# Block-sparse attention with a mixture-of-experts layer: first-stage order, place of the second token half's front, and the last item in halves

## The chip, the cores and the metric

The kernel runs on all eight cores of one Trainium2 chip, in two dies of four. Each core takes a quarter of the tokens' output and there is no traffic between cores. The time is that of the slowest core, in microseconds (us) of the device; matters of order below are those inside one core, with its five engines: TensorE (PE, with its weight loads, PEld), VectorE (DVE), ScalarE (ACT), GpSimd (POOL) and SyncE (SP, which only issues DMAs here).

## The reference, cut to what matters

```
Q, K, V = heads(X Wq' + bq), heads(X Wk' + bk), heads(X Wv' + bv)      # 4 x 2048 x 256, 16 heads of 16
Qh, Kh, Vh = means of Q, K, V over blocks of 32 tokens                 # 64 blocks
low = Qh Kh' / 4 ;  rm = row maxima of low ;  norm = low - rm (+5000 on the diagonal band)
thresh = 256th largest of norm, per head                               # the search
exact softmax sums over the block pairs with norm >= thresh, block means for all others
x = layernorm(X + attention)
probs = softmax(x router + bias) ; top 2 of 16, normalised
routed = w[15] * x + sum over 15 experts of w[e] * down_e( silu(x gate_e) * (x up_e) )
shared = down( silu(causal conv of 3 taps over x) * (x shared_up) )
out = layernorm(x + shared + routed)
```

A core computes 1024 tokens (half a sequence) of the output: keys and values for all 2048 tokens of its sequence, queries for its own 1024.

## The kernel before, in words

The program is three functions that run one after another, and within each every engine has its own list of instructions in an order written out by hand; engines wait for each other on semaphores only. An engine never passes over an instruction whose wait is not met.

`prepare` (profiled from 0 to about 93 us). SP loads X transposed (`xt`, in five pieces into the room of `gu_w`), ScalarE's queue loads `wq`, `wk`, `bias_qk` and `small` (L271 to L273). DVE adds up the tokens of each block (`xsum`, L345 and L349). PE makes the exact keys and queries in 24 products (`product(m)`, L470; two for one tile of 128 features by 512 tokens, each of 32-bit operands), sixteen of them for the keys. In between it makes, from `xsum`, the block means of Q and K (L512) and of V (`block_values`, L491), and `low` (L524). The constants on L166 say where: products 0 and 1 go ahead of the means, 2 to 5 behind them, 6 and 7 behind `low`. ScalarE copies the means out (L284), DVE spreads them by head (`qbd`, L357), PE multiplies (L524), and DVE takes the row maxima (L379) and `norm`. Then comes the search: DVE counts 33 times how many values reach a threshold (L391), PE adds the counts over partitions (L593), and the next threshold follows. PE fills its time between counts with the rest of the products and of the values.

`attend` (to about 447 us): for each of 16 heads, maxima on DVE of scores from PE, then exponentials on ScalarE and products with the values on PE.

`ffn` (to the end): two halves of 512 tokens (`chunk(0)`, `chunk(1)`), each with 16 items: 15 experts and, as item 15, the shared layer. Numbered through, items are 0 to 31. For one item PE does `up` (12 products of 512 columns; 24 for the shared layer), ScalarE the SiLU (`sg`, L1404), DVE the product `hh` (L1558), ScalarE its high half `h_hi` (`h_first`, L1390), POOL the low half `h_lo` (L1342), PE `down` (12 products, L1729 to L1731, into one of two `yd` buffers), and DVE adds `yd`, weighted, into `ysum` (`add_y`, four instructions, L1566). PE runs `up(e)` and then `down(e-2)`. ScalarE does `h_first(e-1)` behind the SiLU of item e.

Within the items of the first half stands the front of the second: layernorm sums on DVE (`front_a`, L1459, at item 3), the root on ScalarE (`front_ln`, at item 4), the normalised tokens on DVE (`front_b`, L1440, at item 5), their transposition on PE (after `down` at item 8), and the router's part. The shared layer's weights are split into a high and a low half by ScalarE and POOL (`split_shared`): four rows of 256 columns at item 4, the fifth at item 6. After the last item DVE does the second half's layernorm and SP stores 512 tokens (L1312).

Of the kernel before, what the change touches and what calls it, by code (L numbers as in the profile page):

```python
# [23 lines left out]
P = 128  # L24
# [62 lines left out]
def prepare(nc, t, scr, keep):  # L87

    with ExitStack() as ctx:
# [49 lines left out]
        w_in, wv_in, small_in, search_in = sem("w_in"), sem("wv_in"), sem("small_in"), sem("search_in")  # L139
# [26 lines left out]
        EARLY, AFTER_MEANS, BEFORE_SEARCH = 2, 6, 8  # L166
# [5 lines left out]
        with nc.Block() as block:  # L172
# [296 lines left out]
            def _(pe):  # L469
# [50 lines left out]
                block_values()  # L520
# [8 lines left out]

                own_maxima()  # L530
# [695 lines left out]
def ffn(nc, t, att, xh, hmv, hflag, identity, out, gu_w, down_w, xin):  # L1226
# [5 lines left out]
    with ExitStack() as ctx:  # L1232
# [11 lines left out]
        SHARED_GU_AT, SHARED_DOWN_AT = 4, 6  # L1244
# [42 lines left out]
        y_ready = sem("y_ready")  # L1287
        router_in, shared_in = sem("router_in"), sem("shared_in")
# [9 lines left out]
        FRONT = 18  # L1298
        routed, haloed = yd[:, 1, 0, 0:TJ * HEADS], yd[:, 1, 2, 0:HALVES * HALO].rearrange("p (a t) -> p a t", t=HALO)
        FINISH = 2  # L1300

        SHARED_PARTS = (slice(0, TAPS + 1), slice(TAPS + 1, TAPS + 2))

        with nc.Block() as block:
            @block.sync
            def _(sp):
                def tokens(ap, ch):
                    return ap[ds(ch * CHUNK, CHUNK)].rearrange("(j p) d -> p j d", p=P)

# [9 lines left out]
                for ch in range(QCH):  # L1319
                    store(ch, ch % 2)  # L1320

                for s in range(QCH):
                    sp.wait_ge(y_out[s], 16)

            @block.gpsimd
            def _(pool):
# [3 lines left out]
                def split_shared(i):  # L1330

                    pool.wait_ge(shared_hi_ready, i + 1)
                    part = SHARED_PARTS[i]
                    nc.gpsimd.tensor_tensor(sh_lo[:, part], sh_w[:, part], sh_hi[:, part], ALU.subtract).then_inc(shared_lo_ready, 1)

                for n in range(QCH * ITEMS):
                    if n == SHARED_GU_AT:
                        split_shared(0)
                    if n == SHARED_DOWN_AT:
                        split_shared(1)  # L1340
                    pool.wait_ge(h_hi_ready, n + 1)
                    nc.gpsimd.tensor_tensor(h_lo[:, n % HRING], hh[:, n % ITEMS % 2], h_hi[:, n % HRING], ALU.subtract).then_inc(h_lo_ready, 1)  # L1342

            @block.scalar
            def _(act):
# [31 lines left out]
                def split_shared(i):  # L1377
# [3 lines left out]
                    part = SHARED_PARTS[i]  # L1381
# [519 lines left out]
```

## Time and profile before

| What | us |
|---|---|
| Median of 3 timed runs (607.49 to 607.98) | 607.86 |
| The profiled execution's own time | 605.47 |
| Its span on the slowest core, 7 (the cores: 601.2 to 603.7) | 603.7 |
| Busy PE / DVE / ACT / POOL on that core | 545.8 / 487.2 / 381.4 / 215.7 |

The span runs from a core's first instruction to its last, and 1.8 us of the execution's time lie outside it. "Busy" says that an instruction was in the engine, and PE's spans overlap and are modelled at their ends. A row of the timeline gives the start, the duration, the engine, the line, the operation and its operands, and in brackets how long the engine had been idle before it and what released it. A row of the table of stretches gives the window and its length, then busy time and number of instructions of PE, PEld, DVE, ACT and POOL, then the granted clock of TensorE as a share of its higher level, the busy share of the DMA engines, and GB/s.

### The profile page before, as it was taken

To read this page: it belongs to the slowest core of one execution; us is meant where nothing else is said; L and a number is where in the kernel's file an instruction comes from. 1 tells how busy PE (TensorE), PEld (TensorE's weight loads), DVE (VectorE), ACT (ScalarE), POOL (GpSimd) and SP (SyncE) were. 2 spreads that over 40 slices of the span, in tenths; PEclk is the share of its full clock that TensorE was granted. 3 is DMA by queue.
4 is the path that set the end of the run, shared out by engine and by line. 5 is a ranking of instruction groups with operands and counts; after the bars stand their busy time and mean duration, and the time that the engine had idled before them with its cause. 6 is when DMAs were issued, how large, how long until landed. Compare 5 with 4: busy or idle time off the path is not lost. (4 is left out here: it accounts for less than half of the span.)

```text
span 603.7 us, 12226 instructions; the slowest of 8 cores (601.2 to 603.7 us)
## 1 busy us (share of the span) xinstructions
PE 545.8 (90%) x4579; PEld 216.1 (36%) x4579; DVE 487.2 (81%) x838; ACT 381.4 (63%) x733; POOL 215.7 (36%) x284
## 2 busy tenths in 40 slices
PE   1966767899999999999999999999969899999993
PEld 0622432122233232323232323233325466556652
DVE  2388787999999999999999999995336976786545
ACT  1443110079999999999999999999764544242223
POOL 8063340201523553255424542355301332233321
PEclk9999996579999999999999999999988999999998
DMA  8332941044477547854686558651110000001001
GB/s 219 98 123 70 128 48 61 4 62 71 87 112 124 82 89 105 128 90 88 104 135 97 100 93 133 99 95 33 36 46 1 2 2 0 1 2 36 0 1 35
DMA packets 35297, 42.88 MB, mean 71 GB/s; under 512 B 8291, under 2 KB 25829, under 8 KB 35238
## 3 DMA queue, kind: packets, MB, share of 16 engines
q1 hardware_dynamic: 34598, 41.46, 38.0%
q10 hardware_dynamic: 640, 0.64, 0.5%
q8 instruction: 36, 0.59, 0.5%
q14 instruction: 23, 0.19, 0.1%
HBM read 33.02 MB, written 6.56 MB: 66 GB/s over the span
## 5 line engine op out<-in xcount | busy, mean ns | idle before, releaser
L952 DVE TENSOR_REDUCE mx<-s 128x1 f32<-128x1024 f32 x256 | 296.8, 1217 | 10.3 <-PE s L1087 8.8
L929 ACT ACTIVATE pt<-s 128x512 f32<-128x512 f32 x512 | 272.7, 600 | 27.1 <-PE s L1103 24.4
L1087 PE MATMUL s<-ka,qa 64*128 64x512 f16 x512 | 169.3, 407 | 5.7 <-DVE mx L952 2.9
L1127 PE MATMUL acc<-pt,v 128*32 128x256 f32 x2048 | 164.3, 393 | 0.9
L1103 PE MATMUL s<-qa,ka 64*128 64x512 f16 x512 | 160.8, 386 | 0.8 <-issue 0.5
L1127 PEld LDWEIGHTS acc<-pt,v 128*32 128x32 f32 x2048 | 40.9, 108 | 100.4 <-ACT pt L929 64.6
L1342 POOL TENSOR_TENSOR h_lo<-hh,h_hi 128x512 f16<-128x512 f32 x32 | 37.0, 1158 | 105.0 <-ACT h_hi L1390 105.0
L1692 PE MATMUL gu<-x_hi,gu_w 128*128 128x512 f16 x232 | 73.6, 378 | 0.8 <-DVE hh L1558 0.8
L1103 PEld LDWEIGHTS s<-qa,ka 64*128 64x128 f16 x512 | 35.4, 93 | 103.6 <-ACT pt L929 79.0
L1404 ACT ACTIVATE sg<-gu 128x512 f32<-128x512 f32 x32 | 19.1, 596 | 78.2 <-PE gu L1692 74.7
L840 POOL TENSOR_TENSOR mb<-mfull,down 128x8 f16<-128x8 f32 x16 | 3.5, 221 | 158.7 <-DVE mfull L956 158.7
L1558 DVE TENSOR_TENSOR hh<-sg,gu 128x512 f32<-128x512 f32 x32 | 21.9, 685 | 38.8 <-issue 30.6
L1566 DVE SCALAR_TENSOR_TENSOR ysum<-yd,comb,ysum 128x256 f32<-128x256 f32 x120 | 49.7, 476 | 1.1 <-PE yd L1731 1.0
L1087 PEld LDWEIGHTS s<-ka,qa 64*128 64x128 f16 x512 | 34.5, 94 | 29.3 <-DVE mx L952 24.3
L1692 PE MATMUL gu<-x_lo,gu_w 128*128 128x512 f16 x116 | 43.9, 379 | 0.0
L1729 PE MATMUL yd<-down_w,h_hi 128*128 128x256 f16 x120 | 32.7, 273 | 3.5 <-POOL h_lo L1342 1.9
L1731 PE MATMUL yd<-down_w,h_lo 128*128 128x256 f16 x120 | 32.7, 273 | 0.0
L1730 PE MATMUL yd<-down_w,h_hi 128*128 128x256 f16 x120 | 32.7, 273 | 0.0
L1692 PEld LDWEIGHTS gu<-x_hi,gu_w 128*128 128x128 f16 x232 | 22.6, 98 | 25.6 <-DVE hh L1558 1.1
L480 PE MATMUL ps_qk<-gu_w,wk 128*128 128x512 f32 x32 | 19.4, 721 | 13.0 <-DMA bias_qk<-in_bias_qk 13.0
L853 POOL TENSOR_TENSOR em<-em,sh 128x512 f16<-128x512 f16 x16 | 18.5, 1159 | 29.9 <-ACT sh L903 29.9
L391 DVE TENSOR_SCALAR_CACHE_REDUCE maskb<-norm,st 128x512 f16<-128x512 f32 x33 | 24.6, 746 | 1.2
(266 smaller groups left out, 603.8 us busy)
## 6 DMA issues: line engine op xcount, KB each, us to landing
qa<-s_q SPq DMA_DIRECT2D x96, 128.0 KB, 4.4
ka<-s_k SPq DMA_DIRECT2D x96, 64.0 KB, 4.7
qa<-em SPq DMA_DIRECT2D x134, 16.0 KB, 1.8
s_k<-parts SPq DMA_DIRECT2D x8, 256.0 KB, 2.2
s_wide<-em SPq DMA_DIRECT2D x15, 128.0 KB, 5.7
qa<-s_wide SPq DMA_DIRECT2D x30, 64.0 KB, 4.4
gu_w<-in_gate SPq DMA_DIRECT2D x15, 128.0 KB, 4.7
gu_w<-in_up SPq DMA_DIRECT2D x15, 128.0 KB, 4.5
```

The costliest lines, as they stand in the source:

```text
L391: nc.vector.tensor_scalar(maskb[:], norm[:], v, 0.0, ALU.is_ge, ALU.add, accum_out=CNT).then_inc(counted, 1)
L929: nc.scalar.activation(pt[:, tile % PTS], s2[:, entry % RINGS], ACT.Exp, scale=1.0 / SCORE_UNIT).then_inc(s2_free, 1)
L952: nc.vector.reduce_max(mx[:, h % TINY, tq, half:half + 1], s1[:, entry % 2].rearrange("p a k -> p (a k)"), AX_X).then_inc(s1_free, 1)
L1087: mm = nc.tensor.matmul(s1[:, entry % 2, w % 2], qa[0:ROWS, h % 2, kc, tq * P:(tq + 1) * P], ka[0:ROWS, h % 2, kc * CHUNK:(kc + 1) * CHUNK ...
L1103: nc.tensor.matmul(s2[:, entry % RINGS], ka[ROWS:P, h % 2, k * P:(k + 1) * P], qa[ROWS:P, h % 2, k // 4, c * CHUNK:(c + 1) * CHUNK], start ...
L1127: last = nc.tensor.matmul(acc[i * VW:(i + 1) * VW, h % 2], v[:, h, k], probs, start=(k == 0), stop=(k == KT - 1))
L1342: nc.gpsimd.tensor_tensor(h_lo[:, n % HRING], hh[:, n % ITEMS % 2], h_hi[:, n % HRING], ALU.subtract).then_inc(h_lo_ready, 1)
L1566: last = nc.vector.scalar_tensor_tensor(ysum[:, s, j], yd[:, e % 2, j], weight, ysum[:, s, j], ALU.mult, ALU.add)
L1692: last = nc.tensor.matmul(dst, w, x[:, s, a, c0:c0 + CHUNK], start=(i == 0), stop=(i == len(passes) - 1))
L1729: nc.tensor.matmul(yd[:, e % 2, j], h_hi[:, n % HRING, cols], hi, start=True, stop=False)
L1730: nc.tensor.matmul(yd[:, e % 2, j], h_hi[:, n % HRING, cols], lo, start=False, stop=False)
L1731: last = nc.tensor.matmul(yd[:, e % 2, j], h_lo[:, n % HRING, cols], hi, start=False, stop=True)
```

## The change

In `prepare`, ScalarE's queue loads `wk` first and signals it on a semaphore of its own; `bias_qk` and `wq` follow. PE waits for `wk` alone before its first products, does products 0 to 5, waits for the other two loads, makes the means, does products 6 and 7, then `low`, and `block_values` only behind `low`.

In `ffn`, the second half's front stands at items 5 (`front_a`), 6 (root) and 7 (`front_b`); the shared weights are split in five pieces of 256 columns at items 5, 7, 9, 11 and 13. Near the end ScalarE does `h_first(29)` ahead of the SiLU of item 30, and `h_first(30)` ahead of that of item 31; PE does `down(29)` ahead of `up(31)`. Item 31 and what follows it goes in two halves: SiLU, `hh`, `h_hi` and `h_lo` by columns 0 to 255 and 256 to 511, `down`, `add_y`, statistics, root, normalisation and store by two token tiles each.

```diff
-        EARLY, AFTER_MEANS, BEFORE_SEARCH = 2, 6, 8
+        EARLY, AFTER_MEANS, BEFORE_SEARCH = 6, 8, 8
@@ prepare, scalar
-                for dst, src in ((wq, t["wq"]), (wk, t["wk"]), (bias_qk, t["bias_qk"])):
+                act.dma_start(wk[:], t["wk"]).then_inc(wk_in, 16)
+                for dst, src in ((bias_qk, t["bias_qk"]), (wq, t["wq"])):
                     act.dma_start(dst[:], src).then_inc(w_in, 16)
...
-                act.wait_ge(w_in, 16 * 3)
+                act.wait_ge(w_in, 16 * 2)
@@ prepare, tensor
-                pe.wait_ge(w_in, 16 * 3)
+                pe.wait_ge(wk_in, 16)
                 for m in range(EARLY):
                     product(m)
+                pe.wait_ge(w_in, 16 * 2)
...
                 pe.wait_ge(means_copied, 1)
-                block_values()
                 pe.wait_ge(qbd_ready, 1)
...
+                block_values()
                 own_maxima()
@@ ffn
-        SHARED_GU_AT, SHARED_DOWN_AT = 4, 6
+        SHARED_AT = (5, 7, 9, 11, 13)
+        TAKE_AT, VARIANCE_ROOT_AT, NORMALISE_AT = 5, 6, 7
@@ ffn, sync
+                def store_half(i):
+                    sp.wait_ge(end_y, i + 1)
+                    js = slice(i * HALF_J, (i + 1) * HALF_J)
+                    sp.dma_start(tokens(out, QCH - 1)[:, js], y[:, (QCH - 1) % 2, js]).then_inc(y_out[(QCH - 1) % 2], 16)
@@ ffn, gpsimd
-                for n in range(QCH * ITEMS):
-                    if n == SHARED_GU_AT:
-                        split_shared(0)
-                    if n == SHARED_DOWN_AT:
-                        split_shared(1)
+                for n in range(LAST):
+                    if n in SHARED_AT:
+                        split_shared(SHARED_AT.index(n))
                     pool.wait_ge(h_hi_ready, n + 1)
...
+                for i in range(2):
+                    pool.wait_ge(end_hi, i + 1)
+                    part = slice(i * D, (i + 1) * D)
+                    nc.gpsimd.tensor_tensor(h_lo[:, LAST % HRING, part], hh[:, LAST % 2, part], h_hi[:, LAST % HRING, part],
+                                            ALU.subtract).then_inc(end_lo, 1)
@@ ffn, scalar
+                        ahead = not nxt and e >= ITEMS - 2
+                        if ahead:
+                            h_first(ch * ITEMS + e - 1)
                         act.wait_ge(gu_ready, ch * RING + p + 1)
...
+                        if not nxt and e == ITEMS - 1:
+                            end_item(p)
+                            continue
...
-                        if ch or e:
+                        if (ch or e) and not ahead:
                             h_first(ch * ITEMS + e - 1)
...
-                        if nxt and e == 4:
+                        if nxt and e == VARIANCE_ROOT_AT:
                             front_ln(ch + 1, 1 - s)
@@ ffn, vector
+                        if not nxt and e == ITEMS - 1:
+                            add_y(ch, ITEMS - 3)
+                            end_h_parts(p)
+                            continue
...
-                            if e == 3:
+                            if e == TAKE_AT:
                                 front_a(ch + 1, 1 - s, base)
-                            if e == 5:
+                            if e == NORMALISE_AT:
                                 front_b(ch + 1, 1 - s, base)
...
-                for e in (ITEMS - 2, ITEMS - 1):
-                    add_y(QCH - 1, e)
-                finish_variance(QCH - 1)
-                finish(QCH - 1)
+                add_y(QCH - 1, ITEMS - 2)
+                end_add_y()
+                end_variance()
+                end_normalise()
@@ ffn, tensor
-                        if ch or e >= 2:
+                        if (ch or e >= 2) and (nxt or e < ITEMS - 1):
                             down(*divmod(ch * ITEMS + e - 2, ITEMS))
+                        if not nxt and e == ITEMS - 2:
+                            down(ch, ITEMS - 3)
...
                 down(QCH - 1, ITEMS - 2)
-                down(QCH - 1, ITEMS - 1)
+                end_down()
```

PE at the start of the program, before; L480 is a key product, L512 the means, L491 the block values, L524 `low`, L501 the row maxima spread by token:

```order
L480 MATMUL ps_qk<-gu_w,wk 128x512 [waits xt_in0,w_in]
L480 MATMUL ps_qk<-gu_w,wk 128x512
L512 MATMUL ps_m<-xsum,wq 128x64 [waits blocks_summed]
L512 MATMUL ps_m<-xsum,wq 128x64 x3
L512 MATMUL ps_m<-xsum,wk 128x64 x4
L480 MATMUL ps_qk<-gu_w,wk 128x512 [waits xt_in0]
L480 MATMUL ps_qk<-gu_w,wk 128x512
L480 MATMUL ps_qk<-gu_w,wk 128x512 [waits xt_in1]
L480 MATMUL ps_qk<-gu_w,wk 128x512
L491 MATMUL ps_m<-wv,xsum 64x256 [waits wv_in,means_copied]
L491 MATMUL ps_m<-wv,xsum 64x256 x3
L524 MATMUL ps_m<-means,qbd 64x64 [waits qbd_ready]
```

The same place of PE in the changed program (L481 products, L514 means, L525 `low`, L492 block values):

```order
L481 MATMUL ps_qk<-gu_w,wk 128x512 [waits xt_in0,wk_in]
L481 MATMUL ps_qk<-gu_w,wk 128x512
L481 MATMUL ps_qk<-gu_w,wk 128x512 [waits xt_in0]
L481 MATMUL ps_qk<-gu_w,wk 128x512
L481 MATMUL ps_qk<-gu_w,wk 128x512 [waits xt_in1]
L481 MATMUL ps_qk<-gu_w,wk 128x512
L514 MATMUL ps_m<-xsum,wq 128x64 [waits blocks_summed,w_in]
L514 MATMUL ps_m<-xsum,wq 128x64 x3
L514 MATMUL ps_m<-xsum,wk 128x64 x4
L481 MATMUL ps_qk<-gu_w,wk 128x512 [waits xt_in1]
L481 MATMUL ps_qk<-gu_w,wk 128x512
L525 MATMUL ps_m<-means,qbd 64x64 [waits qbd_ready,means_copied]
```

Four products went from behind the means to ahead of them, two from behind `low` to ahead of it, and the block values from ahead of `low` to behind it.

DVE in items 3 to 5 of the first half, before; L1558 is `hh`, L1566 `add_y`, L1459 to L1453 `front_a`:

```order
L1566 SCALAR_TENSOR_TENSOR ysum<-yd,comb,ysum 128x256 [waits yd_ready,yd_free]
L1566 SCALAR_TENSOR_TENSOR ysum<-yd,comb,ysum 128x256 x3
L1459 TENSOR_TENSOR xin<-xin,att 128x4x16 [waits yd_free]
L1448 BN_STATS stats<-xin 128x6 [waits seq]
L1448 BN_STATS stats<-xin 128x6 x3
L1451 MEMSET carrier 128x1 [waits seq]
L1453 BN_AGGR mv<-stats 128x2 x4
L1558 TENSOR_TENSOR hh<-sg,gu 128x512 [waits h_lo_ready,silu_done]
```

From the same addition on in the changed program (L1594 is `hh`, L1602 `add_y`, L1495 to L1489 `front_a`):

```order
L1602 SCALAR_TENSOR_TENSOR ysum<-yd,comb,ysum 128x256 [waits yd_ready,yd_free]
L1602 SCALAR_TENSOR_TENSOR ysum<-yd,comb,ysum 128x256 x3
L1594 TENSOR_TENSOR hh<-sg,gu 128x512 [waits h_lo_ready,silu_done,yd_free]
L1602 SCALAR_TENSOR_TENSOR ysum<-yd,comb,ysum 128x256 [waits yd_ready]
L1602 SCALAR_TENSOR_TENSOR ysum<-yd,comb,ysum 128x256 x3
L1594 TENSOR_TENSOR hh<-sg,gu 128x512 [waits h_lo_ready,silu_done,yd_free]
L1602 SCALAR_TENSOR_TENSOR ysum<-yd,comb,ysum 128x256 [waits yd_ready]
L1602 SCALAR_TENSOR_TENSOR ysum<-yd,comb,ysum 128x256 x3
L1495 TENSOR_TENSOR xin<-xin,att 128x4x16 [waits yd_free]
L1484 BN_STATS stats<-xin 128x6 [waits seq]
```

`front_a` moved behind two more pairs of `hh` and `add_y`.

ScalarE at the end of the program, before; L1404 is the SiLU, L1390 `h_hi`, L1355 the root:

```order
L1404 ACTIVATE sg<-gu 128x512 [waits h_ready,gu_ready]
L1390 ACTIVATE h_hi<-hh 128x512 [waits yd_ready,h_ready]
L1404 ACTIVATE sg<-gu 128x512 [waits h_ready,gu_ready]
L1390 ACTIVATE h_hi<-hh 128x512 [waits yd_ready,h_ready] x2
L1350 ACT_TABLE_LOAD
L1350 ACTIVATE idle<-eps 128x1
L1355 ACTIVATE std<-mv,eps 128x4 [waits var2]
```

The same end in the changed program (L1443 the SiLU, L1404 `h_hi`, L1416 and L1421 the halves of item 31, L1429 the halves of the root):

```order
L1443 ACTIVATE sg<-gu 128x512 [waits h_ready,gu_ready]
L1404 ACTIVATE h_hi<-hh 128x512 [waits yd_ready,h_ready]
L1416 ACTIVATE sg<-gu 128x256 [waits h_ready,gu_ready]
L1416 ACTIVATE sg<-gu 128x256
L1421 ACTIVATE h_hi<-hh 128x256 [waits end_h,yd_ready]
L1421 ACTIVATE h_hi<-hh 128x256 [waits end_h]
L1365 ACT_TABLE_LOAD
L1365 ACTIVATE idle<-eps 128x1
L1429 ACTIVATE std<-mv,eps 128x2 [waits end_var] x2
```

The `h_hi` of item 30 stood behind the SiLU of item 31 and now stands ahead of it.

## Rows read from the trace of the kernel before

**Rows 1.** Table of stretches, core 7: from the first count to the masks.

```profile
29.25:90.41 61.16, 42.97 (x181) 20.59 (x180) 50.86 (x189) 18.98 (x35) 27.62 (x32) 0.97 0.46 91
```

**Rows 2.** Timeline of the first stage, core 7: start, duration, engine, line, operands.

```profile
0.73 0.42 ACTq L272 DMA_DIRECT2D wq<-in_wq  x1
...
13.01 3.78 PE L480 MATMUL ps_qk<-gu_w,wk 128*128 128x512 f32 x4 [13.01 <-DMA bias_qk<-in_bias_qk]
...
14.30 1.41 DVE L349 TENSOR_REDUCE xsum<-gu_w 128x16 f32<-128x512 f32 x2 [1.52 <-DMA gu_w<-in_xt]
...
18.19 1.92 PE L512 MATMUL ps_m<-xsum,wk 128*128 128x64 f32 x8
...
19.89 4.85 PE L480 MATMUL ps_qk<-gu_w,wk 128*128 128x512 f32 x8
...
21.10 1.94 DVE L357 TENSOR_TENSOR qbd<-means,small 128x512 f32<-128x512 f32 x2 [5.40 <-ACT means L284]
...
25.59 1.11 PE L524 MATMUL ps_m<-means,qbd 128*64 128x64 f32 x32
...
26.73 0.69 DVE L379 TENSOR_REDUCE rm<-ps_m 128x8 f32<-128x512 f32 x1 [3.48 <-PE ps_m L524]
```

**Rows 3.** DMA issues: operands, queue, count, KB each, median us from issue to landing.

```profile
out<-y SPq DMA_DIRECT2D x2, 512.0 KB, 3.0
...
wq<-in_wq ACTq DMA_DIRECT2D x1, 256.0 KB, 6.9
...
s_lowm<-down_w SPq DMA_DIRECT2D x1, 256.0 KB, 2.0
```

**Rows 4.** Timeline of the same stage on core 1.

```profile
core 1 of [0, 1, 2, 3, 4, 5, 6, 7], span 601.2 us
...
12.52 3.78 PE L480 MATMUL ps_qk<-gu_w,wk 128*128 128x512 f32 x4 [12.52 <-DMA bias_qk<-in_bias_qk]
...
18.00 3.65 PE L480 MATMUL ps_qk<-gu_w,wk 128*128 128x512 f32 x8
...
23.65 0.69 DVE L379 TENSOR_REDUCE rm<-ps_m 128x8 f32<-128x512 f32 x1 [2.31 <-PE ps_m L524]
```

**Rows 5.** Timeline around the two places of the layernorm fronts, core 7.

```profile
447.32 0.23 DVE L1459 TENSOR_TENSOR xin<-xin,att 128x64 f32<-128x64 f32 x1 [0.72 <-PEq L744]
...
475.56 2.13 POOL L1334 TENSOR_TENSOR sh_lo<-sh_w,sh_hi 128x1024 f16<-128x1024 f32 x1 [0.73 <-ACT sh_w L1383]
...
475.67 2.09 DVE L1459 TENSOR_TENSOR xin<-xin,att 128x64 f32<-128x64 f32 x1
...
480.25 0.39 PE L1692 MATMUL gu<-x_hi,gu_w 128*128 128x512 f16 x1 [0.79 <-DVE hh L1558]
...
483.76 0.28 PE L1729 MATMUL yd<-down_w,h_hi 128*128 128x256 f16 x1 [0.74 <-POOL h_lo L1342]
...
484.92 1.95 DVE L1440 TENSOR_SCALAR x<-xin,mv,rstd 128x256 f32<-128x256 f32 x4
```

**Rows 6.** Chain of waits at the end: start, duration, what.

```profile
580.18 2.59 PE gu L1692 x12
...
584.08 5.20 PE gu L1692 x24
```

**Rows 7.** Timeline of the end, core 7.

```profile
590.50 2.27 POOL L1342 TENSOR_TENSOR h_lo<-hh,h_hi 128x512 f16<-128x512 f32 x2 [5.35 <-ACT h_hi L1390]
...
591.71 0.28 PE L1729 MATMUL yd<-down_w,h_hi 128*128 128x256 f16 x1 [1.13 <-POOL h_lo L1342]
...
593.30 1.66 DVE L1566 SCALAR_TENSOR_TENSOR ysum<-yd,comb,ysum 128x256 f32<-128x256 f32 x4 [1.02 <-PE yd L1731]
...
600.26 0.39 SPq L1312 DMA_DIRECT2D out<-y  x1
```

**Rows 8.** Table of stretches, core 7: the start of attention.

```profile
94.00:125.00 31.00, 26.98 (x70) 4.12 (x74) 29.43 (x26) 3.97 (x8) 4.68 (x10) 0.50 0.09 26
125.00:130.00 5.00, 5.00 (x44) 1.02 (x44) 3.81 (x5) 2.80 (x6) 0.00 (x0) 0.69 1.03 134
```

More of the change, by code:

```diff
@@ L1287, in ffn @@
         y_ready = sem("y_ready")
+        end_silu, end_h, end_hi, end_lo, end_yd, end_added, end_stats, end_var, end_std, end_rec, end_y = (
+            sem(n) for n in ("end_silu", "end_h", "end_hi", "end_lo", "end_yd", "end_added", "end_stats", "end_var", "end_std", "end_rec", "end_y"))
         router_in, shared_in = sem("router_in"), sem("shared_in")
@@ L1396, in front_exp, with end_item, end_roots @@
                     preload(ACT.Silu)
+                def end_item(p):
+                    for i in range(2):
+                        part = slice(i * D, (i + 1) * D)
+                        nc.scalar.activation(sg[:, LAST % 2, part], gu[:, p % 2, 0, part], ACT.Silu, scale=1.0 / W_UNIT).then_inc(end_silu, 1)
+                    act.wait_ge(yd_ready, LAST - HRING + 1 + 2)
+                    for i in range(2):
+                        part = slice(i * D, (i + 1) * D)
+                        act.wait_ge(end_h, i + 1)
+                        nc.scalar.activation(h_hi[:, LAST % HRING, part], hh[:, LAST % 2, part], ACT.Copy).then_inc(end_hi, 1)
+                def end_roots():
+                    preload(ACT.Sqrt)
+                    for i in range(2):
+                        js = slice(i * HALF_J, (i + 1) * HALF_J)
+                        act.wait_ge(end_var, i + 1)
+                        nc.scalar.activation(std[:, 1, js], mv[:, 1, js, 1], ACT.Sqrt, bias=eps[:, 0:1]).then_inc(end_std, 1)
                 def chunk(ch, s, nxt):
@@ L1410, in chunk @@
                             root(mv[:, 1, :, 1], var2, std2, ch, 1)
[L1411 to L1415 removed]
+                        if ch == 0 and e in SHARED_AT:
+                            split_shared(SHARED_AT.index(e))
+                        if nxt and e == VARIANCE_ROOT_AT:
                             front_ln(ch + 1, 1 - s)
@@ L1426, in _ @@
                     chunk(ch, ch % 2, ch < QCH - 1)
-                h_first(QCH * ITEMS - 1)
-                root(mv[:, 1, :, 1], var2, std2, QCH, 1)
+                end_roots()
             @block.vector
@@ L1713, in up, with end_down @@
                     last.then_inc(gu_ready, 1)
+                def end_down():
+                    hi, lo = sh_hi[:, TAPS + 1], sh_lo[:, TAPS + 1]
+                    pe.wait_ge(yd_free, LAST + 1)
+                    for i in range(2):
+                        pe.wait_ge(end_lo, i + 1)
+                        for j in range(i * HALF_J, (i + 1) * HALF_J):
+                            cols = slice(j * P, (j + 1) * P)
+                            nc.tensor.matmul(yd[:, LAST % 2, j], h_hi[:, LAST % HRING, cols], hi, start=True, stop=False)
+                            nc.tensor.matmul(yd[:, LAST % 2, j], h_hi[:, LAST % HRING, cols], lo, start=False, stop=False)
+                            last = nc.tensor.matmul(yd[:, LAST % 2, j], h_lo[:, LAST % HRING, cols], hi, start=False, stop=True)
+                        last.then_inc(end_yd, 1)
                 def down(ch, e):
```

62 lines of the change are left out of this document (47 added, 15 removed).

## The prediction

> **What bounds the kernel now.** I read first the spans of the cores, then the busy time in the stretch of the search, then the timeline of the first stage on the slowest core and on a faster one, then the timeline of the experts' front, then the chain of waits at the end.
>
> The search is a chain on DVE: of 61.16 us from the first count to the masks, DVE is busy 50.86, and what it lacks is short waits for PE's sums over partitions [rows 1]. Nothing in it can start before the row maxima at 26.73, so whatever makes these earlier moves the search and all behind it. What ends last ahead of them is PE's own order: the spread means `qbd` are ready at 21.10 + 1.94 = 23.04, but `low` starts only at 25.59, since four products and the block values stand ahead of it on PE [rows 2]. Ahead of that, PE begins at 13.01, when the last of three loads lands, though the first landed 6.9 us after its issue at 0.73, at 7.63 [rows 2, 3]. And it begins slowly: four passes take 3.78 us, 0.94 each, the pace of 1.2 GHz, against 3.65 for eight (0.46) at 18.00 on core 1 [rows 2, 4]. On core 7 eight passes from 19.89 still take 4.85, so the faster pace comes there only some 9 us after the first product; on core 1 it is there by 18.00, at most 5.5 us after 12.52. So core 1 has its row maxima at 23.65, 3.08 us ahead of core 7, and its span is 2.5 us shorter (601.2 against 603.7) [rows 4]: 0.81 of a gain here reaches the end.
>
> In the experts PE sets the pace, one item each 584.08 - 580.18 = 3.90 us [rows 6], and idles at two places that the change touches: 0.79 us until DVE's `hh`, late because `front_a` stands ahead of it, and 0.74 until POOL's `h_lo` [rows 5]. At the end PE idles 1.13 us until POOL's `h_lo` of item 30, which begins at 590.50 since ScalarE's `h_hi` for it stands behind the SiLU of item 31; from 593.30 to the store at 600.26 DVE is never idle long [rows 7].
>
> **The first stage.** `wk` takes the place of `wq` in the queue: PE can begin at 7.63. Twelve passes (six products) now come before the means. If the pace rises 4.5 us after the first, as on core 1, 4.8 passes are done by 12.1 at 0.94, and the other 7.2 at 0.46 take 3.3: done at 15.4. The block sums are complete at 14.30 + 1.41 = 15.71 as now (no byte is added ahead of them), and `wq` and the bias, now behind `wk`, have landed by then, since all three had landed by 13.01 [rows 2]. The means then start at 15.75. At the fast pace they take 18.00 - (12.52 + 3.78) = 1.7 on core 1 [rows 4]; I take 1.9: 17.65. From the end of the means to `qbd` it is 23.04 - (18.19 + 1.92) = 2.93 now [rows 2], on ScalarE and DVE, so 20.6; products 6 and 7 lie beside it (four passes, 1.8, done at 19.5). `low` takes 1.11 [rows 2] and DVE starts at 21.8 instead of 26.73: 4.9 earlier. The block values, behind `low`, lie beside DVE's maxima and `norm`, and their copy stands on ScalarE where it stood; if that cover were gone they would cost about a microsecond. Of 4.9, 0.81 reach the end: **4.0**.
>
> The bounds. If the pace rises 9.1 us after the first product, as on core 7, 9.7 passes are done by 16.7, the rest at 17.8, the means at 19.7, `qbd` at 22.6, row maxima at 23.8: 2.9 earlier, 2.4 at the end. If it does not rise in time at all, twelve passes end at 18.9, the means (3.3 on core 7, from 16.79 to 20.11) at 22.2, four passes at 26.0, `low` at 27.1 or later: nothing gained, 0.4 or somewhat more lost. I take the value nearest to core 1, because all twelve passes now stand in one block with nothing between them, whereas on core 7 the means' small products came between.
>
> **The experts' front.** `front_a` is four kinds of instruction, moved with its DVE waits from item 3 to item 5; the root, with both its table loads, from item 4 to 6 on ScalarE; `front_b` from 5 to 7. Items 3 and 4 are those in which DVE is late anyway, with two additions in one item. In the new place it follows a caught-up DVE. The two idle times, 1.53 together, go; up to 1.9 if PE's modelled ends hide some. What becomes late next is `front_b`: PE wants its tokens for the transposition behind `down` of item 8. From the end of `up` at item 7 to there PE has 3.90 + 1.31 = 5.2 us of work (1.31 = 3.90 - 2.59 for a `down` [rows 6]). DVE has to do `hh` (0.7, as for the 128x512 operand at 26.73 [rows 2]), an addition (1.66 [rows 7]) and `front_b` (1.95 with POOL at work, and its reciprocal [rows 5]), with a SiLU of about the same 0.7 ahead: 5.0 to 5.2. So 0 to 0.5 comes back. The shared weights' pieces cost the same columns in more instructions, on two engines with idle time. I take **1.6** (0.9 to 1.9).
>
> The add in `front_a` took 2.09 us beside POOL's 2.13 us split, against 0.23 alone [rows 5]. The Trainium skill ("SBUF — State Buffer", "SBUF: two separate sides") says that the port pair which VectorE and GpSimd share is an exclusive lock, so a two-input DVE instruction waits out a whole GpSimd one; the row agrees, and by that rule alone the split by pieces caps such a wait at one short instruction, with the same sum.
>
> **The end.** `down(29)` goes ahead of `up(31)`, so `up(31)` ends 1.31 later, at 590.6; `down(30)`, whose input is ready by then, follows at once and ends at 591.9, against 591.71 + 1.31 = 593.0 now [rows 6, 7]. DVE's addition for item 30 starts 1.1 earlier. Item 31 in halves must be there when that addition ends, at 593.9: half a SiLU, `hh`, `h_hi` at about 0.4 each, POOL's half of 1.14 (2.27 for two [rows 7]), half a `down` 0.65, and hand-overs: about 593.6. So DVE has no new gap. Its column work stays; I charge 0.2 for seven more waits. The last store is issued 0.9 earlier, and carries 256 KB: such a store lands in 2.0 us, one of 512 KB in 3.0 [rows 3], so 0 to 1.0 more. I take **1.6** (0.5 to 2.0).
>
> The Trainium skill ("DMA: Bandwidth & Descriptors", "Anatomy of one DMA") gives a transfer a fixed part of about 2.0 us beside its bytes, which speaks against halving: by its figures a half saves an estimated 0.6 us, and the end would bring 1.5 instead of 1.6. Rows 3 give up to 1.0.
>
> **The sum.** 4.0 + 1.6 + 1.6 = 7.2. The profiled execution took 605.47 us; so 598.3. The runs' median is 607.86, 2.39 above that, and I carry this over: 600.7.
>
> **The rivals.**
> 1. *The clock is late.* PE's pace rises as late as on core 7, or falls again while PE waits for the block sums. For: seen on core 7, and one slow core of eight sets the time. Against: one unbroken block of products. 2.4 instead of 4.0: 602.3.
> 2. *The front's wait moves to the transposition.* DVE reaches `front_b` late and PE waits there what it waited before. For: 5.0 to 5.2 against 5.2 us is no margin. Against: DVE is not behind at item 6. Front at zero: 602.3.
> 3. *The start is hidden.* Attention waits for operand loads, not the search. For: these loads pass through memory. Against: core 1's shorter span. Only front and end count: 604.7.
> 4. *Slower.* In attention's first 31 us TensorE runs at 0.50 of its clock, DVE being busy 29.43 of them, and rises only as PE fills up, 0.69 from 125 to 130 [rows 8]. If, after an earlier start, the rise came later, PE, then fully busy, would lose 0.5 us per us. From 14.4 us later on this eats the whole gain; at 20 us later the kernel takes 610.7. Against: core 1 started 3 us earlier and kept 2.5.
>
> **How the numbers follow.** Forecast 0.70, rivals 0.14, 0.07, 0.05 and 0.04. The likeliest gives 600.7. All upper ends together (4.9 + 1.9 + 2.0) give 599.1; all lower ones without rivals (2.4 + 0.9 + 0.5) give 604.1. I take 599.0 to 603.7, which holds rivals 1 and 2 too. A difference of 0.2% (1.2 us) is about what a measurement can tell here: faster 0.96, within it 0.01, slower 0.03.
>
> **What would show it.** First PE product near 7.7; row maxima near 21.8 on every core, the cores' spans within about 1 us of each other; first maxima of attention about 4 us earlier. No idle time of PE at items 6 and 7 of the first half, under 0.5 us ahead of the transposition. `down(30)` directly behind `up(31)`; the last store 0.9 us nearer to `up(31)`'s former end. Wrong if the products end after 16.7, if PE waits more than 0.5 us at the transposition, or if DVE gets a gap between the additions of items 30 and 31.

## The result and the profile after

The changed kernel takes 602.77 us (median of 20 runs, 599.16 to 643.66), the kernel before 606.46 (20 runs, 604.67 to 642.87). The ratio is 0.9931 with an interval of 0.9912 to 0.9949, about 4.2 us less (3.1 to 5.3); runs in which one die was disturbed are left out of it, not out of the medians. The forecast was 600.7 and a gain of 7.2. The profiled execution took 602.48 us, its longest span 600.7 on core 0.

The cores no longer end together. Mean granted clock by core:

```profile
core 0: 600.7 us, clock 0.949
core 1: 599.8 us, clock 0.949
...
core 4: 592.9 us, clock 0.956
```

Before, the spans were 601.2 to 603.7. Core 4 is 10.8 us shorter than the slowest core was, core 0 only 3.0. Two things set the cores apart, one in the first stage and one in the experts. First the timeline of the first stage on core 4:

```profile
5.85 8.16 PE L481 MATMUL ps_qk<-gu_w,wk 128*128 128x512 f32 x12 [5.85 <-DMA wk<-in_wk]
...
14.01 1.08 PE L514 MATMUL ps_m<-xsum,wq 128*128 128x64 f32 x8
...
15.82 1.94 PE L481 MATMUL ps_qk<-gu_w,wk 128*128 128x512 f32 x4
...
16.98 1.92 DVE L358 TENSOR_TENSOR qbd<-means,small 128x512 f32<-128x512 f32 x2 [3.11 <-ACT means L285]
...
19.04 1.15 PE L525 MATMUL ps_m<-means,qbd 128*64 128x64 f32 x32 [1.29 <-DVE qbd L358]
...
20.23 0.69 DVE L380 TENSOR_REDUCE rm<-ps_m 128x8 f32<-128x512 f32 x1 [1.12 <-PE ps_m L525]
```

and on core 6:

```profile
14.83 1.39 DVE L350 TENSOR_REDUCE xsum<-gu_w 128x16 f32<-128x512 f32 x2 [0.93 <-DMA gu_w<-in_xt]
...
16.36 1.08 PE L514 MATMUL ps_m<-xsum,wq 128*128 128x64 f32 x8 [2.12 <-DVE xsum L350]
...
18.75 3.03 PE L481 MATMUL ps_qk<-gu_w,wk 128*128 128x512 f32 x4
...
23.23 0.69 DVE L380 TENSOR_REDUCE rm<-ps_m 128x8 f32<-128x512 f32 x1 [1.12 <-PE ps_m L525]
```

These answer to [rows 2, 4]. PE starts when `wk` lands, at 5.85 and 7.00 instead of 13.01. On core 4 the twelve passes end just as the block sums are ready, and everything behind them runs at the fast pace: `low` now waits for `qbd`, no longer for PE's own order. On core 6 the last pieces of `x` land later (its block sums end at 16.22, core 4's at 13.86), PE waits 2.12 for the block sums, and the two products behind the means take 0.76 a pass again instead of 0.48. DVE takes the row maxima at 20.2 to 23.2 over the eight cores.

The second thing, in the table of stretches (PE, PEld, DVE, ACT, POOL busy, then the granted clock), core 0 and then core 4:

```profile
468.00:480.00 12.00, 10.67 (x55) 5.75 (x54) 9.85 (x25) 3.10 (x7) 2.94 (x3) 0.81 0.01 3
...
468.00:480.00 12.00, 12.00 (x77) 7.28 (x75) 9.33 (x28) 6.77 (x13) 2.95 (x3) 1.00 0.00 1
```

and in the chain of waits of core 0:

```profile
476.55 3.15 PE gu L1775 x12
...
485.31 2.59 PE gu L1775 x12
```

On cores 0 and 1 alone TensorE is granted 0.81 of its clock in two stretches of the experts, about 466 to 483 and 545 to 560. An item's twelve passes take 3.15 there instead of 2.59. From DVE's first addition of the experts (the one that opens the first half's front, at 447.32 in [rows 5]) to the end of the span it is 152.5 to 153.4 on cores 2 to 7 (156.3 to 156.7 before), but 157.4 and 157.7 on cores 0 and 1.

The front, core 4, PE's waits from 455 to 575 and the timeline:

```profile
PE yd L1825 <- DVE ysum L1602: 1.6, 1, 1.6
PE gu L1775 <- DVE hh L1594: 0.2, 1, 0.2
```

```profile
473.30 0.67 POOL L1346 TENSOR_TENSOR sh_lo<-sh_w,sh_hi 128x256 f16<-128x256 f32 x1
474.00 0.22 DVE L1495 TENSOR_TENSOR xin<-xin,att 128x64 f32<-128x64 f32 x1
...
482.30 1.38 DVE L1476 TENSOR_SCALAR x<-xin,mv,rstd 128x256 f32<-128x256 f32 x4
```

Of the waits 0.79 and 0.74 [rows 5] 0.2 is left; the wait of 1.6 for the first `ysum` was there before and was not touched. The addition takes 0.22 (2.09 before) and the normalisation 1.38 (1.95).

The end on core 0, the chain and then the timeline:

```profile
584.59 5.20 PE gu L1775 x24
```

```profile
591.13 1.66 DVE L1602 SCALAR_TENSOR_TENSOR ysum<-yd,comb,ysum 128x256 f32<-128x256 f32 x4
591.34 1.29 POOL L1356 TENSOR_TENSOR h_lo<-hh,h_hi 128x256 f16<-128x256 f32 x2 [6.06 <-ACT h_hi L1421]
...
592.16 0.27 PE L1806 MATMUL yd<-sh_hi,h_hi 128*128 128x256 f16 x1 [1.06 <-POOL h_lo L1356]
...
593.09 1.42 DVE L1627 SCALAR_TENSOR_TENSOR ysum<-yd,ysum 128x256 f32<-128x256 f32 x4 [0.30 <-PE yd L1808]
...
598.06 0.37 SPq L1319 DMA_DIRECT2D out<-y  x1
```

Counted from the end of `up(31)` (589.79 here, 589.28 in [rows 6]) and with the 1.31 of the `down(29)` that now lies ahead of it taken off: the addition of item 30 starts 1.37 earlier than in [rows 7], that of item 31 ends 1.11 earlier (at 594.51; before, it ended at 596.42), the last store is issued 1.40 earlier, and from there to the end of the span it is 2.64 instead of 3.44. Together 2.20.

### The profile page after: what moved, and what is told of

It is laid out like the page before. It is cut to its first block and busy times, and to the rows that moved or that the text cites. A ratio compares the mean times of both kernels' runs of the same rounds, so it can differ in the third digit from the quotient of the medians.

```text
span 600.7 us, 12240 instructions; the slowest of 8 cores (592.9 to 600.7 us)
## 1 busy us (share of the span) xinstructions
PE 550.3 (92%) x4579; PEld 216.3 (36%) x4579; DVE 486.1 (81%) x839; ACT 380.7 (63%) x740; POOL 216.2 (36%) x288
## 5 line engine op out<-in xcount | busy, mean ns | idle before, releaser
L1775 PE MATMUL gu<-x_hi,gu_w 128*128 128x512 f16 x232 | 76.2, 390 | 0.0
L1443 ACT ACTIVATE sg<-gu 128x512 f32<-128x512 f32 x31 | 18.5, 596 | 76.8 <-PE gu L1775 73.3
L1594 DVE TENSOR_TENSOR hh<-sg,gu 128x512 f32<-128x512 f32 x31 | 21.3, 686 | 38.0 <-issue 30.3
L1602 DVE SCALAR_TENSOR_TENSOR ysum<-yd,comb,ysum 128x256 f32<-128x256 f32 x120 | 49.7, 477 | 1.3 <-PE yd L1827 1.1
L1775 PE MATMUL gu<-x_lo,gu_w 128*128 128x512 f16 x116 | 45.3, 390 | 0.0
L1825 PE MATMUL yd<-down_w,h_hi 128*128 128x256 f16 x120 | 33.5, 280 | 1.3 <-DVE ysum L1602 1.3
L1826 PE MATMUL yd<-down_w,h_hi 128*128 128x256 f16 x120 | 33.6, 280 | 0.0
L1775 PEld LDWEIGHTS gu<-x_hi,gu_w 128*128 128x128 f16 x232 | 23.2, 100 | 26.0 <-issue 6.1
L481 PE MATMUL ps_qk<-gu_w,wk 128*128 128x512 f32 x32 | 19.7, 738 | 7.4 <-DMA wk<-in_wk 7.4
L392 DVE TENSOR_SCALAR_CACHE_REDUCE maskb<-norm,st 128x512 f16<-128x512 f32 x33 | 24.6, 746 | 1.2
(282 smaller groups left out, 603.7 us busy)
```

Source lines behind the costliest of these rows:

```text
L392: nc.vector.tensor_scalar(maskb[:], norm[:], v, 0.0, ALU.is_ge, ALU.add, accum_out=CNT).then_inc(counted, 1)
L1602: last = nc.vector.scalar_tensor_tensor(ysum[:, s, j], yd[:, e % 2, j], weight, ysum[:, s, j], ALU.mult, ALU.add)
L1775: last = nc.tensor.matmul(dst, w, x[:, s, a, c0:c0 + CHUNK], start=(i == 0), stop=(i == len(passes) - 1))
L1825: nc.tensor.matmul(yd[:, e % 2, j], h_hi[:, n % HRING, cols], hi, start=True, stop=False)
L1826: nc.tensor.matmul(yd[:, e % 2, j], h_hi[:, n % HRING, cols], lo, start=False, stop=False)
```

## The experiments

My theory was that each part gives its own and the parts add up, and that the 0.81 belongs to the chip or the moment (A). The rival was that work without gaps brings it, so that the parts together give less than apart (B). The kernels ran in three groups, each on one chip with the kernel before beside it (medians 605.8, 604.7 and 605.5). Marks of their profiles, in us: the start of the row maxima on DVE, counted from the span's start, and the time from the first addition of the experts to the end:

| Kernel | Ratio, interval | Row maxima: mean of the cores (range) | First addition of the experts to the end, mean |
|---|---|---|---|
| before, first profile | | 25.4 (23.6 to 26.7) | 156.5 |
| before again | 1.0008 (0.9987 to 1.003) | 24.0 (22.3 to 27.5) | 156.6 |
| first stage alone | 0.9962 (0.9946 to 0.9979) | 22.4 (21.0 to 23.5) | 156.4 |
| front alone | 0.999 (0.997 to 1.0009) | 24.5 (22.8 to 28.6) | 155.1 |
| end alone | 0.9955 (0.9938 to 0.9972) | 25.1 (22.8 to 27.6) | 154.2 |
| whole change again | 0.9897 (0.987 to 0.9923) | 21.4 (20.4 to 22.3) | 153.0 |
| eight products first | 0.9931 (0.9906 to 0.9957) | 22.6 (21.5 to 23.8) | 152.5 |
| front and end | 0.9942 (0.992 to 0.9964) | 24.0 (23.1 to 25.7) | 153.1 |
| first stage and end | 0.9927 (0.99 to 0.9954) | 21.6 (21.0 to 22.0) | 154.3 |
| `wk` first, old order | 0.9963 (0.9949 to 0.9978) | 26.6 (25.4 to 28.4) | 153.0 |
| new order, old loads | 0.9953 (0.9934 to 0.9972) | 26.2 (25.4 to 27.2) | 152.6 |
| block values in the old place | 0.9927 (0.9897 to 0.9956) | 22.6 (21.2 to 25.5) | 152.8 |
| end in one piece | 0.9958 (0.9941 to 0.9975) | 22.2 (20.9 to 24.1) | 156.2 |

**The parts alone.** The kernel before, unchanged, to see what a difference must exceed:

> The kernel before, unchanged, as a control. Theory A (the 0.81 clock in the experts comes to this chip's die 0 with any order of the work): its records show stretches at about 0.81 between the experts' start and end on some cores too, the spans of cores 0 and 1 are 2 to 8 us above those of cores 4 to 7 (601 to 604). Theory B (the change itself brings the 0.81 clock, by taking out the idle times of TensorE): no such stretch here, all spans 601 to 604. Ratio to itself 1.000 in both.

It came out at 1.0008. Then each part put into the kernel before. The first stage:

```diff
-        EARLY, AFTER_MEANS, BEFORE_SEARCH = 2, 6, 8
+        EARLY, AFTER_MEANS, BEFORE_SEARCH = 6, 8, 8
...
+                act.dma_start(wk[:], t["wk"]).then_inc(wk_in, 16)
+                for dst, src in ((bias_qk, t["bias_qk"]), (wq, t["wq"])):
...
-                block_values()
                 pe.wait_ge(qbd_ready, 1)
...
+                block_values()
                 own_maxima()
...
```

> The first stage of the change alone. Theory A (its gain is there, 4 us or more on an undisturbed core): row maxima at 20 to 23 us on every core, the front of the experts starting 3 to 6 us earlier than before on cores 4, 5 and 7, and a ratio of 0.993 to 0.995. Rival (the slowest core decides, and on one core of eight the clock falls again while TensorE waits for the block sums): row maxima as above, but the latest core's experts start only 2 us earlier, ratio 0.996 to 0.998. Theory B of the 0.81 clock expects none of it here, since the experts are as before.

The front and the five pieces:

```diff
-        SHARED_GU_AT, SHARED_DOWN_AT = 4, 6
+        SHARED_AT = (5, 7, 9, 11, 13)
+        TAKE_AT, VARIANCE_ROOT_AT, NORMALISE_AT = 5, 6, 7
...
```

> The later front and the split of the shared weights in five alone. Theory A: the two idle times of TensorE at items 6 and 7 (0.79 and 0.74 us) go, under 0.5 us comes at the transposition, 1.6 to 1.9 us less between the experts' start and the end on an undisturbed core, ratio 0.997. Theory B (the unbroken work brings the 0.81 clock): stretches at 0.81 here and none in the kernel before; ratio 1.000 to 1.005.

The end in two halves:

```diff
+                        if not nxt and e == ITEMS - 2:
+                            down(ch, ITEMS - 3)
...
-                down(QCH - 1, ITEMS - 1)
+                end_down()
...
```

> The last item and the finish in two halves alone. Theory A: the last store is issued 0.9 us or more nearer to the end of the last item's first products and the end comes 1.6 to 2.0 us earlier on every core; ratio 0.997. Rival (splitting costs as much as it gives: more waits, two stores): 0 to 0.5 us, ratio 0.999 to 1.000. The two idle times at items 6 and 7 stay.

The first stage gave 2.3 us (0.0038 of 605.8), the end 2.7, both beyond their intervals; the front 0.6, inside its own. In the table the front is plainer: 156.5 falls to 155.1. The ratio of the first stage is the one that its rival gave, not theory A's; in its profile PE idles 2.32 ahead of the means on core 7, whose row maxima come 8.1 behind the start of the means, against 0.76 and 6.2 on core 1. None of these profiles shows 0.81 in the experts.

**The parts together.** The whole change once more, with no edit of it:

> The whole change, once more, on the same chip as its parts. Theory A (each part gives its own, the parts add up, and the granted clock of 0.81 seen on cores 0 and 1 of the first profile of this kernel belongs to that run or chip): by the parts run alone 0.9962 - 1 - 0.001 - 0.0045, a ratio near 0.991 (about 600 us beside 605.5), mean granted clock of each core near 0.955, no stretch at 0.81 between 128 and 590 us. Theory B (the work without gaps brings the clock down): cores 0 and 1 again at a mean clock of 0.950 or less in most executions, a ratio near 0.993 to 0.995, and stretches at 0.81 in the experts' products.

Front and end without the first stage:

```diff
-        EARLY, AFTER_MEANS, BEFORE_SEARCH = 6, 8, 8
+        EARLY, AFTER_MEANS, BEFORE_SEARCH = 2, 6, 8
...
-                act.dma_start(wk[:], t["wk"]).then_inc(wk_in, 16)
-                for dst, src in ((bias_qk, t["bias_qk"]), (wq, t["wq"])):
+                for dst, src in ((wq, t["wq"]), (wk, t["wk"]), (bias_qk, t["bias_qk"])):
...
+                block_values()
                 pe.wait_ge(qbd_ready, 1)
...
```

> The first stage as before, the experts' second front and the end as changed. Alone they gave 1.5 and 2.3 us between the start of the experts and the end of the span. Theory A: 3.8 us together, 152.7 from the first addition of the experts to the end, ratio near 0.994, mean clocks near 0.957 on all cores. Theory B (PE without gaps in the experts is what lowers the clock): cores 0 and 1 show 0.81 in the experts' products here too, 157 there, and the ratio is 0.997 to 1.000.

First stage and end without the front:

```diff
-        SHARED_AT = (5, 7, 9, 11, 13)
-        TAKE_AT, VARIANCE_ROOT_AT, NORMALISE_AT = 5, 6, 7
+        SHARED_AT = (4, 6)
+        TAKE_AT, VARIANCE_ROOT_AT, NORMALISE_AT = 3, 4, 5
...
```

> The changed first stage and end, the experts' second front and shared split as before. Theory A: 2.7 us at the start and 2.3 at the end for each core, ratio 0.992 to 0.994, mean clocks near 0.955. Theory B: if the gaps of 0.79 and 0.74 us in the experts keep the clock up, no core shows 0.81 here and cores 0 and 1 are no slower than the others, while the whole change shows it in the same call; if the earlier start is what brings it, cores 0 and 1 are below 0.950 here too and the ratio is 0.995 or more.

The whole change now gave 0.9897, 6.2 us, and its cores lie close together again:

```profile
core 3: 596.2 us, clock 0.948
...
core 6: 594.8 us, clock 0.953
```

Those are the longest and the shortest of the eight spans. No stretch of four us between 460 and 584 is granted less than 0.98 on any core, here or in any other of the twelve profiles. So the same instructions run without it, and B falls as a property of the kernel. From the differences inside this group the first stage is worth 2.7 (0.9942 to 0.9897), the front 1.8 (0.9927 to 0.9897; 1.3 by the table), and the end 2.2 (by the table: 156.5 to 153.0 is 3.5, less the 1.3 of the front). Each ratio's interval is some 1.5 us wide to either side, so the differences of ratios are rough. The steadier measure is the mean of the eight cores' spans over all the runs that a ratio is made from: alone, the first stage takes 1.9 off it (601.8 to 599.9), the front 1.3 and the end 2.4, and the whole change takes off 5.5 (601.33 to 595.85). The parts add up. Whether 0.81 came from the chip of the first comparison or from something else at that time no run here tells, and it stays open.

**What in the first stage does it.** The load of `wk` first, with the old order of products:

```diff
-        EARLY, AFTER_MEANS, BEFORE_SEARCH = 6, 8, 8
+        EARLY, AFTER_MEANS, BEFORE_SEARCH = 2, 6, 8
...
+                block_values()
                 pe.wait_ge(qbd_ready, 1)
...
-                block_values()
                 own_maxima()
```

> The changed kernel with the first stage's products and block values in the old order (two products ahead of the block means, four behind, two behind the block sums' products, block values ahead), the load of wk first as in the change. If the load is what brings the start forward, row maxima stay near the changed kernel's 21.5 (mean of the cores) and the ratio is within 0.002 of 0.9897. If the order does, they go back to 24 and the ratio to 0.994, that of the kernel with the first stage as before.

The new order, with the old loads:

```diff
-                act.dma_start(wk[:], t["wk"]).then_inc(wk_in, 16)
-                for dst, src in ((bias_qk, t["bias_qk"]), (wq, t["wq"])):
+                for dst, src in ((wq, t["wq"]), (wk, t["wk"]), (bias_qk, t["bias_qk"])):
...
-                pe.wait_ge(wk_in, 16)
+                pe.wait_ge(w_in, 16 * 3)
                 for m in range(EARLY):
                     product(m)
-                pe.wait_ge(w_in, 16 * 2)
```

> The changed kernel with the loads in the old order (wq, wk, the bias; the first product waits for all three). If the order of the products brings the start forward by itself, the six products start 1 to 2 later but end before 17, and row maxima come at 22 to 23, ratio 0.990 to 0.992. If the load is needed, the six products now end at 17 to 18, behind the block sums, and row maxima come at 24 or later, ratio 0.994 or more.

Neither works alone: row maxima at 26.6 and 26.2, later even than before (24.0 to 25.4). PE of core 0 in the first of the two:

```profile
8.40 3.78 PE L481 MATMUL ps_qk<-gu_w,wk 128*128 128x512 f32 x4 [8.40 <-DMA wk<-in_wk]
15.60 1.94 PE L514 MATMUL ps_m<-xsum,wq 128*128 128x64 f32 x8 [3.42 <-DVE xsum L350]
17.33 1.91 PE L514 MATMUL ps_m<-xsum,wk 128*128 128x64 f32 x8
19.04 5.87 PE L481 MATMUL ps_qk<-gu_w,wk 128*128 128x512 f32 x8
```

and in the second, with the end of the block sums:

```profile
11.07 8.31 PE L480 MATMUL ps_qk<-gu_w,wk 128*128 128x512 f32 x12 [11.07 <-DMA bias_qk<-in_bias_qk]
...
13.15 0.69 DVE L349 TENSOR_REDUCE xsum<-gu_w 128x16 f32<-128x512 f32 x1 [0.35 <-DMA gu_w<-in_xt]
...
19.22 1.00 PE L512 MATMUL ps_m<-xsum,wq 128*128 128x64 f32 x8
```

With the early load alone PE does two products, idles 3.42 until the block sums, and starts again at the slow pace (means 1.94 and 1.91, where core 4 above has 1.08). With the order alone six products begin only at 11.07 and hold up the means until 19.22, though the block sums were there at 13.84. Together the six products about fill the time between `wk` and the block sums, and where they do they leave PE at the fast pace. I had expected one or the other to carry the gain; it is the pair.

Eight products ahead of the means, against PE's idle time there:

```diff
-        EARLY, AFTER_MEANS, BEFORE_SEARCH = 6, 8, 8
+        EARLY, AFTER_MEANS, BEFORE_SEARCH = 8, 8, 8
```

> The changed kernel with all eight first products ahead of the block means (six there, and two behind, in the changed kernel). If TensorE's idle stretch ahead of the block means is what costs (its clock falls while it waits for the block sums), the products end by 18 at the full clock on every core, and where the block sums come late (core 6: 16.2) nothing is lost: row maxima between 21.5 and 23 on all cores, ratio 0.000 to 0.003 below the changed kernel's. If the order behind the means decides, the means start 1.0 to 2.0 later on the cores whose block sums are there at 13.9 (core 4), and row maxima move from 20.2 to 22: cores alike, the ratio within 0.002 of the changed kernel's.

Core 4:

```profile
6.15 9.69 PE L481 MATMUL ps_qk<-gu_w,wk 128*128 128x512 f32 x16 [6.15 <-DMA wk<-in_wk]
15.68 1.00 PE L514 MATMUL ps_m<-xsum,wq 128*128 128x64 f32 x8
...
20.63 1.23 PE L525 MATMUL ps_m<-means,qbd 128*64 128x64 f32 x32 [3.06 <-DVE qbd L358]
```

The means come later, and nothing is left to lie beside the making of `qbd`, so PE now idles 3.06 there. Row maxima are 1.2 later in the mean and the search takes 0.7 more, 1.9 us together; the experts are 0.5 shorter in the table, for a reason that no run shows. Between 0.9931 and 0.9897 lie 2.1 us, and the two intervals overlap. Of the second expectation the row maxima came (21.9 on core 4); the ratio rose by 0.0034 where it allowed 0.002.

Block values back ahead of `low`:

```diff
                 pe.wait_ge(means_copied, 1)
+                block_values()
                 pe.wait_ge(qbd_ready, 1)
...
-                block_values()
                 own_maxima()
```

> The changed kernel with the block values back in their old place, ahead of the products that give the row maxima. They take 1.1 of TensorE, and TensorE waits there for the masked means 0.3 (core 6 of the first profile) to 1.3 (core 4). If they fit into that wait, row maxima move by less than 0.5 and the ratio stays within 0.001 of 0.9897; the granted clock, which after the change is 0.6 in 24 to 28, may hold, and the first counts of the search then wait 0.3 for TensorE and not 0.6: a gain of 0.4. If not, row maxima come 1.0 later and the ratio is 0.0015 higher.

This is unclear by its interval. On six cores row maxima are at 21.2 to 22.6, as without the edit. On cores 0 and 4, where PE had idled longest for the block sums (2.97 and 2.59), they are at 25.5 and 24.9. Late sums alone do not do it: on core 6 they end at 16.32, as late as core 0's 16.35, but its products began at 8.10 and filled the time, and its row maxima are at 22.6. Core 0:

```profile
16.50 1.33 PE L514 MATMUL ps_m<-xsum,wq 128*128 128x64 f32 x8 [2.97 <-DVE xsum L350]
...
19.33 3.73 PE L481 MATMUL ps_qk<-gu_w,wk 128*128 128x512 f32 x4
22.98 1.56 PE L492 MATMUL ps_m<-wv,xsum 128*64 128x256 f32 x8
24.38 1.10 PE L526 MATMUL ps_m<-means,qbd 128*64 128x64 f32 x32
```

So the block values do fit into PE's wait for `qbd` on a core whose products filled the time. Where PE has idled 2.97 it is slow again (3.73 for four passes), no wait for `qbd` is left, and the block values, 1.56 long, lie on the path. What they add there is less than the 3 us between the cores: in the last run below, whose first stage is the changed one, two cores idle 2.96 and 3.01 and have their row maxima 8.1 and 8.2 behind the start of the means, where cores 0 and 4 here need 9.0, so 0.8 to 0.9 is the block values' and some 2 us (8.1 against 6.2) the slow pace's. The search, from the row maxima to attention's first maxima, was 69.7 long, not shorter (69.1 in the whole change run again): what I hoped for the first counts did not come.

**What in the end does it.** The end in one piece, `down(30)` still directly behind `up(31)`:

```diff
-        HALF_J = TJ // 2
+        HALF_J = TJ
...
-                    for i in range(2):
-                        part = slice(i * D, (i + 1) * D)
+                    for i in range(1):
+                        part = slice(0, 2 * D)
...
```

> The changed kernel with the last item and the finish in one piece, the product down(30) still directly behind up(31). The end as changed gave 2.3 us. If the halves carry it, as the forecast had it for the most part (0.7 from the silu chain, 0.9 from the store), from the experts' first addition to the end goes from 153.0 to 154.5 and the ratio from 0.9897 to 0.992. If the place of down(30) carries it, it stays below 153.6 and the ratio within 0.001.

From the experts to the end it is 156.2, against 153.0 with halves and 155.1 with the old end and the new front. Core 0:

```profile
588.92 0.27 PE L1806 MATMUL yd<-sh_hi,h_hi 128*128 128x256 f16 x1 [2.24 <-POOL h_lo L1356]
590.51 1.42 DVE L1627 SCALAR_TENSOR_TENSOR ysum<-yd,ysum 128x256 f32<-128x256 f32 x4 [2.12 <-PE yd L1808]
```

PE waits 2.24 for `h_lo` and DVE 2.12 for PE, where the halves leave 1.06 and 0.30. The new order of `down` and `h_first` by itself loses about 1 us (155.1 to 156.2): before, `down(29)` and `down(30)` both lay between `up(31)` and `down(31)`, which followed without a wait; now `down(30)` alone lies there. The halves win 3 on top of the new order (156.2 to 153.0, the smaller last store included). What they would win with the old order was not run.

## Why the prediction was right and wrong

**The first stage, 4.0 forecast, 2.3 to 2.7 measured.** The mechanism came as described: PE at work before 7.7, the products done at 14.0 on core 4 (15.4 forecast) and at 14.8 at the latest, row maxima at a mean of 21.7 (21.8 forecast; its own terms add up to 21.7). That the mean hits is in part two errors that cancel: the means started at 15.29 in the mean of the cores, 0.46 ahead of the 15.75, and from there to the row maxima it was 6.46 instead of 6.05. The step that failed is the size of the old start, "21.8 instead of 26.73". 26.73 is the latest of eight cores in one execution. Over the five profiles with the old first stage the mean is 24.6 (25.4, 24.0, 24.5, 25.1, 24.0), over the five with the new one 21.9 (21.7, 22.4, 21.4, 21.6, 22.2): 2.7, not 4.9.

Taking the latest core of each profile instead gives 27.23 and 23.05, 4.2 apart, but the runs do not follow that: with the first stage alone the longest span fell by 2.3 on average over the runs that the ratio counts (604.1 to 601.8), and the mean of the cores by 1.9. The factor of 0.81 was too low in return. The search takes 0.3 more (69.0 against 68.7 in the same ten profiles), and the rest of what is gained there arrives: attention's first maxima come 2.5 earlier (93.35 to 90.90; "about 4 us" forecast). A part of that 0.3 is seen in the timeline of the whole change run again, core 7, with its stretch:

```profile
26.77 0.22 DVE L410 TENSOR_SCALAR st<-ps_m,st 128x1 f32<-128x1 f32 x1 [0.69 <-PE ps_m L595]
```

```profile
26.00:28.00 2.00, 2.00 (x4) 0.74 (x4) 1.05 (x6) 0.69 (x3) 2.00 (x2) 0.54 0.65 230
```

One of the first sums waits 0.69 for PE, which stands at about half its clock there (near the 1.2 GHz level) with projection products ahead of it, a pair of which takes 1.75; at the same step core 5 of the kernel before, run again, waits 0.28, and a pair takes 1.10. The forecast did not look at the clock behind the row maxima.

**"Row maxima near 21.8 on every core", spans within 1 us: missed.** They came at 20.2 to 23.2, and the spans were 7.8 apart. The larger part is the block sums, which the forecast had at 15.71 on every core and which ended at 13.86 to 16.22: on core 6 the means start 2.35 later than on core 4 (16.36 against 14.01). The smaller part is rival 1, "falls again while PE waits for the block sums": at the slow pace the 2.35 grow to 3.00 by the row maxima. That rival was priced at 602.3, near the result; but core 0, which ended last, had its row maxima at 22.8, ahead of core 6, and lost its time in the experts.

**The front, 1.6 forecast, 1.3 measured** (154.3 to 153.0 in the table). Both waits went, 0.2 came at an `hh`, and PE did not wait at the transposition: rival 2 did not come. The Trainium skill ("SBUF — State Buffer", "SBUF: two separate sides") was named for the exclusive port pair; in the rows shown above POOL's piece ends at 473.97 and DVE's addition begins at 474.00, and on no core of the nine profiles with the new front does that addition lie beside a piece or take more than 0.23. So they show no wait of the kind, and what a piece would cost it no row here shows.

**The end, 1.6 forecast, 2.2 measured.** By the end of item 31's addition 1.11 was gained (1.1 forecast), but by other numbers: item 30's addition began 1.37 earlier, and "DVE has no new gap" missed, since the hand-over of item 31 left one of 0.30, one of the signs of being wrong that the prediction had named. The charge of 0.2 for more waits was wrong in sign: from the last addition to the last store it is 0.29 shorter, because the root of the first half lies beside the statistics of the second (from 595.48 and 595.36 on core 0). The store gave 0.80 (forecast 0.7). The Trainium skill ("DMA: Bandwidth & Descriptors", "Anatomy of one DMA") led to an estimated 0.6 for it, by figures that the section gives for the GpSimd path, while this store is issued by SP; the trace's 0.80 is a little more. And the forecast gave the credit for the 1.1 to the place of `down(30)`, where the last experiment shows that this place without the halves loses 1.

**The sum.** 2.7 + 1.3 + 2.2 = 6.2, which is what the whole change gave when run again (4.7 to 7.9 by its interval). In the first comparison it was 4.2 (3.1 to 5.3), and the gain of 7.2 lies outside that: 1.3 too much for the first stage and 0.3 for the front, 0.6 too little for the end, and 2.0 that no term and no rival had. In the profiled execution these 2.0 have a cause, the clock of 0.81 on cores 0 and 1, which cost them 4.5 us of experts (157.5 against 153.0). That the other executions lost time in the same way is likely but not shown, as they have no trace. What they have: over the runs that the ratio counts, the spans of cores 4 to 7 have a mean of 595.4, as all cores have in the second comparison (595.9), those of cores 0 to 3 one of 598.4; the mean clock of core 0 has a median of 0.946 and that of cores 4 to 7 one of 0.954; and core 0 was the slowest in 10 of 18. A low mean clock by itself proves no stretch at 0.81, since core 3 of the whole change run again had 0.948 without one.

That 600.7 lies as near as 2.1 to 602.77 is partly luck: the three runs known then gave 607.86 for the kernel before, 1.4 above the 606.46 of twenty. From 606.46 the same gain would have given 599.3, 3.5 off.

**The other rivals.** The start was not hidden (rival 3): without it 0.9942, with it 0.9897. Attention's clock did not rise later (rival 4); core 0 of the whole change run again, to be held against [rows 8], has it back by 128:

```profile
124.00:128.00 4.00, 4.00 (x46) 1.00 (x44) 3.86 (x4) 3.60 (x8) 0.00 (x0) 0.96 0.25 35
```

## What to carry to other kernels

Take the size of a gain at a start that differs from core to core and from run to run from all cores, and from more than one execution where there are several, not from the slowest core of one. An early load and work to put behind it are one edit: here either alone left TensorE waiting or held up the path, and was no better than the old order. Where a chain of hand-overs closes a kernel, a product moved ahead can uncover the hand-over that it hid: here that lost 1 us, and the end gained only with the last item cut in two, so that each engine's second half lies beside the next engine's first.

## What the runs showed of the hardware

In the first comparison two cores of a die were granted 0.81 of TensorE's clock in stretches of some 15 us, while the other two had 1.00. The Trainium skill ("TensorE: Matmul & The Clock Gate", "Seeing it yourself") tells of a limiter that takes a whole die to 13/16, which is this value; the trace agrees on the value and not on the die.

In the first stage the granted clock reads 1.00 where the passes say otherwise: on core 0 of the kernel with `wk` first and the old order every stretch of two from 8 to 30 us has 1.00, yet four passes take 3.78 (0.94 each) and later eight 5.87, against 0.46 at the fast pace [rows 4]. So for these first passes the pace, and not the granted clock, is what this document goes by.
